# Attention scores on Trainium2: two 128-row products and a 64-row pair become three 64-row pairs

## The chip, the cores and the metric

The kernel runs on one core of one Trainium2 chip. The metric is device time in microseconds (us) of that core; a lower time is better. The kernel before takes 692.98 us, the median of three runs from 691.97 to 693.52 us.

## The reference

A block of a model with cross attention and a mixture of experts, for 2048 tokens of 256 channels and 1601 context rows of 192 channels, all in f32:

```python
def l2norm(t): return t / maximum(sqrt(sum(t * t, -1)), 1e-12)
x = stable_layernorm(layernorm(x)) ; q = x @ Wq             # 8 heads of 64 channels
k, v = split(context @ Wkv)                                # one null key and value are put in front
q = l2norm(q) * q_scale ; k = l2norm(k) * k_scale
attn = softmax(8.0 * (q @ k.T))                            # per head, 2048 x 1602
x = x + tanh(g_xattn) * stable_layernorm((attn @ v) @ Wo)
x = x + tanh(g_ffn) * expert_ffn(layernorm(x))             # one of 8 experts per token, gelu
```

What the change touches is `q @ k.T`. The kernel doesn't take it in f32: each of q and k is split into a high half in f16 and a low half in f16 (what the rounding left), and the score is the sum of three products, high by high, high by low and low by high.

## The kernel before, in words

The program has an instruction stream for each engine, written out by hand, and semaphores between them; no planner changes the order. TensorE is PE in the profile.

**Front.** A software pipeline runs over 29 tiles of 128 rows: 13 of keys and values (KT = 13, the last one has 66 rows) and 16 of queries (NT). For each tile PE turns the input (`turn`) and projects it (`project`), ScalarE (ACT) squares it and copies it out, VectorE (DVE) sums squares and forms unit rows, GpSimd (POOL) takes the inverse roots, ACT writes the high halves (`high_halves`, L565), DVE the low halves (`low_halves`, L1125). Four iterations later PE turns the halves (`turn_halves`, L758) into `bank[2]` and `bank[3]`, and ACT (`keep_turned`, L578 and L584), with DVE for queries (L1131), copies the result into `kT` or into `q_now` and `q_later`.

**What is kept.** For each pair of heads `kT` has three rows of blocks of 128 channels: low and high half of the first head on partitions 0 to 63 and 64 to 127, high and low half of the second head, and the two high halves one above the other. A query tile has, for each head, one block of 128 channels with the halves the other way round. So a 128-row matmul of the first block gives low by high plus high by low in one go, and the 64-row product of the third block gives high by high. A key tile costs 12 turning matmuls, a query tile 8.

**Attention loop.** Four blocks of 512 queries (NQB), each with 4 head pairs by 13 key tiles = 52 steps (STEPS), 208 steps in all. In a step PE issues `scores` of the step ahead (L783), then `values` of this step (L803). `scores` writes two PSUM banks of 512 columns (one `pairbank`, two of them in turn), one bank for each head; ACT turns them into probabilities (`exps`, L594); DVE adds them up for the denominators (`add_probs`, L1189). `values` multiplies f32 probabilities with 64 columns of v for each head, one head's result on PSUM partitions 0 to 63 and the other's on 64 to 127. `denominators` (L814) is of the same shape. A pair's division is on DVE (`normalise`, L1194, L1197).

**Behind the loop.** While block `it + 1` runs its first 39 steps, the functions `behind` of each engine put the output projection, two layernorms and the routing of block `it` into fixed steps: on PE `denominators` at step 2, `project_out` at 9 to 12 (L821), `turn_x2` at 26 and 29, `logits` at 32, `ranks` at 35; on DVE `output_factor` at 16; on ACT `scale_outputs` at 17 and 18 and `scale_x1` at 23 and 24 (L608); on POOL what stands between (L500, L503, L505). Each engine runs its own stream in order, so an instruction that waits holds everything behind it on that engine.

**After the loop.** The last block's epilogue, then the expert layers for 23 tiles, whose weights are loaded into the memory of `q_now`, `q_later` and `kT` when the last scores are done.

Of the kernel before, what the change touches and what calls it, by code (L numbers as in the profile page):

```python
# [7 lines left out]
ALU = mybir.AluOpType  # L8
ACT = mybir.ActivationFunctionType
AX = mybir.AxisListType  # L10
F32 = mybir.dt.float32
F16 = mybir.dt.float16
# [4 lines left out]
P = 128  # L17
# [13 lines left out]
def flamingo_block(nc, x, ctx_768, mask, g_xattn, g_ffn, g_norm, Wq, Wkv, null_kv, q_scale, k_scale,  # L31
# [3 lines left out]
    D = q_scale.shape[0]  # L35
    INNER = Wq.shape[1]
    H = INNER // D
    E, _, HID = W1.shape
    G = w_red.shape[1]
    NT = N // P  # L40
    QB = 512
    NQB = N // QB
    TQ = QB // P
    KEYS = M + 1
    KT = -(-KEYS // P)
    TAIL = KEYS - (KT - 1) * P
    CTX_TAIL = TAIL - 1
    PAIRS = H // 2
# [16 lines left out]
    with ExitStack() as ctx:  # L65
        def sb(name, shape, dt=F32):
            return ctx.enter_context(nc.sbuf_tensor(name, shape, dt))

        def sem(name):
            return ctx.enter_context(nc.semaphore(name))  # L70


        pairbank = [ctx.enter_context(nc.psum_tensor(f"pairbank{i}", [P, 1024], F32)) for i in range(2)]
        bank = [ctx.enter_context(nc.psum_tensor(f"bank{i}", [P, 512], F32)) for i in range(4)]
# [3 lines left out]
        ident16 = sb("ident16", [P, P], F16)  # L78
# [27 lines left out]

        q_now = sb("q_now", [P, H, QB], F16)
        q_later = sb("q_later", [P, NQB - 1, H, QB], F16)
        kT = sb("kT", [P, PAIRS, 3, KT * P], F16)
        v = sb("v", [P, KT, INNER])  # L110


# [4 lines left out]
        def part(n):  # L117
            used[0] += n
            assert used[0] <= REGION_COLS
            return region[:, used[0] - n:used[0]]  # L120
# [14 lines left out]
        unit = [part(INNER) for _ in range(2)]  # L135
# [3 lines left out]


        NH = 3
        halves = [part(H * D).bitcast(F16).rearrange("p (r n) -> p r n", r=PAIRS) for _ in range(NH)]
        INNER_TWO, OUTER_TWO = slice(1, 3), slice(0, 4, 3)

        def halves_of(n, hi):
            part_of = INNER_TWO if (n < KT) == hi else OUTER_TWO
            return halves[n % NH].rearrange("p r (o d) -> p r o d", o=4)[:, :, part_of, :]

        def unit_of(n):
            return unit[n % 2].rearrange("p (r i d) -> p r i d", r=PAIRS, i=2)  # L150

        def queries_of(t, i):

            block = q_now[:, :, :] if t < TQ else q_later[:, t // TQ - 1, :, :]
            return block[:, i::2, (t % TQ) * P:(t % TQ + 1) * P]

        used[0] = 0
        NP = 4
# [60 lines left out]
        def by_expert(name):  # L219
# [4 lines left out]
        lmax, score, tiemax, slot_f = (sb(n, [P, TQ]) for n in ("lmax", "score", "tiemax", "slot_f"))  # L224
# [37 lines left out]
        hi_ready, lo_ready, turned16, kept16a, kept16b = (  # L262
            sem(n) for n in ("hi_ready", "lo_ready", "turned16", "kept16a", "kept16b"))
# [34 lines left out]
        def rows_of(kt):  # L298
            return P if kt < KT - 1 else TAIL
# [13 lines left out]
        def projected_outs(half, last=False):  # L313

            if last:
                return pairbank[half][:, :].rearrange("p (t c) -> p t c", t=2)[:, :, 0:C]
            return bank[3 - half][:, :].rearrange("p (t c) -> p t c", t=2)

        def projected_out(j, last=False):
            return projected_outs(j // 2, last)[:, j % 2, :]  # L320
# [4 lines left out]
        block = ctx.enter_context(nc.Block())  # L325
# [204 lines left out]
        def _(act):  # L530
# [30 lines left out]
            def high_halves(n):  # L561
                act.wait_ge(unit_ready, n + 1)
                if n >= NH:
                    act.wait_ge(turned16, n - NH + 1)
                act.activation(halves_of(n, True), unit_of(n), ACT.Copy).then_inc(hi_ready, 1)  # L565

            def centre_x(t):
                if t == 0:
# [5 lines left out]

            def keep_turned(n):
                act.wait_ge(turned16, n + 1)
                if n < KT:
                    act.activation(kT[:, :, 0:3:2, n * P:(n + 1) * P],  # L578
                                   bank[2][:, :].bitcast(F16).rearrange("p (r o n) -> p r o n", r=PAIRS, o=2), ACT.Copy)
                    dst, src = kT[:, :, 1, n * P:(n + 1) * P], bank[3]  # L580
                else:
                    t = n - KT
                    dst, src = queries_of(t, 0), bank[2]
                act.activation(dst, src[:, 0:PAIRS * P // 2].bitcast(F16).rearrange("p (r n) -> p r n", r=PAIRS),  # L584
                               ACT.Copy).then_inc(kept16a, 1)


            def exps(blk, k):
# [42 lines left out]
            for s in range(NU + 4):  # L631
                if s < NU:
                    square(s)
                if 2 <= s < NU + 2:
                    high_halves(s - 2)
                if s >= 4:
                    keep_turned(s - 4)
                if 0 <= s - (KT - 3) < NT:
                    centre_x(s - (KT - 3))
                if s == NU - 1:  # L640
                    act.wait_ge(key_bias_ready, 1)
                    exps(0, 0)
                if s in (NU + 1, NU + 2):
                    exps(0, s - NU)
# [53 lines left out]
        def _(pe):  # L698
# [46 lines left out]
            def turn_halves(n):  # L745
                pe.wait_ge(lo_ready, n + 1)
                if n == 0:
                    pe.wait_ge(small_kept, 1)
                else:
                    pe.wait_ge(kept16a, n)  # L750
                if n > KT:
                    pe.wait_ge(kept16b, n - KT)
                places = ((0, 2, 0, 2), (2, 2, 1, 2), (1, 3, 0, 1)) if n < KT else ((0, 2, 0, 1), (2, 3, 0, 1))
                for half, to, slot, slots in places:
                    dst = bank[to][:, :].bitcast(F16)
                    for pair in range(PAIRS):
                        at = (pair * slots + slot) * P
                        last = pe.transpose(dst[:, at:at + P], halves[n % NH][:, pair, half * D:(half + 2) * D],  # L758
                                            ident16[:, :])
                last.then_inc(turned16, 1)  # L760


# [12 lines left out]
            def scores(blk, k):  # L775
                pair, kt = divmod(k, KT)
                r = rows_of(kt)
                if kt == 0 and not isinstance(blk, int):
                    pe.wait_ge(q_in[pair], blk * 16)
                pe.wait_ge(probs_ready, blk * STEPS + (k + 1))  # L780

                def score(i, order, channels, first):
                    return pe.matmul(pairbank[k % 2][0:r, i * QB:(i + 1) * QB],  # L783
                                     kT[channels, pair, order, kt * P:kt * P + r], q_now[channels, 2 * pair + i, :],
                                     start=first, stop=not first)

                for i in range(2):
                    score(i, 2 * i, slice(0, P), True)  # L790
                for i in range(2):
                    last = score(i, 1, slice(i * D, (i + 1) * D), False)
                last.then_inc(scores_ready, 1)

            def values(blk, k):
# [71 lines left out]
            def step(blk, k, nxt):  # L867
                scores(*nxt)
                values(blk, k)
                pair, kt = divmod(k, KT)  # L870
                if pair >= 1 and kt == norm_step(pair):
                    denominators(blk, pair - 1, pair == 1 and not (isinstance(blk, int) and blk == 0))
# [15 lines left out]
            for s in range(NU + 4):  # L888
# [11 lines left out]
                if s >= 4:  # L900
                    turn_halves(s - 4)
# [44 lines left out]
            last = NQB - 1  # L946
# [4 lines left out]
            for j in range(TQ):  # L951
                pe.wait_ge(attn_ready, last * PAIRS + PAIRS + 2 + j // 2)
                pe.matmul(projected_out(j, True), attnT[PAIRS - 1][:, j * P:(j + 1) * P], wo[:, PAIRS - 1, :],
                          start=False, stop=True).then_inc(y_ready, 1)
# [59 lines left out]
        def _(dve):  # L1014
# [107 lines left out]

            def low_halves(n):
                dve.wait_ge(hi_ready, n + 1)
                dve.tensor_tensor(halves_of(n, False), unit_of(n), halves_of(n, True), ALU.subtract  # L1125
                                  ).then_inc(lo_ready, 1)

            def keep_turned(n):
                t = n - KT
                dve.wait_ge(turned16, n + 1)  # L1130
                dve.tensor_copy(queries_of(t, 1),  # L1131
                                bank[3][:, 0:PAIRS * P // 2].bitcast(F16).rearrange("p (r n) -> p r n", r=PAIRS)
                                ).then_inc(kept16b, 1)

            dve.wait_ge(s_const, 1)
            copy_turned(0)
# [78 lines left out]
            def output_stats(blk, half):  # L1215
                dve.wait_ge(y_ready, blk * TQ + (2 * half + 2))
                for j in (2 * half, 2 * half + 1):
                    dve.bn_stats(bst[:, j, :], projected_out(j, isinstance(blk, int)))
                ep_link(dve.tensor_reduce(mx[:, 2 * half:2 * half + 2], projected_outs(half, isinstance(blk, int)), AX.X,
                                          ALU.max), blk)  # L1220
# [241 lines left out]
```

## Time and profile before

| | before |
|---|---|
| runs, us | 691.97, 692.98, 693.52 |
| profiled execution: span, us | 692.0 (the page gives no time around it) |
| its mean granted TensorE clock | 0.971 |
| PE busy | 649.8 us, 94% |
| DVE busy | 465.9 us, 67% |
| ACT busy | 402.4 us, 58% |
| POOL busy | 179.3 us, 26% |
| first score matmul, last value matmul | at 110 and at 551 us |

The profiled execution lies 0.98 us under the median of the three runs and within their spread. Three stretches can be told apart: the front up to about 110 us, the attention loop up to about 551 us, and the epilogue with the expert layers. In the loop the granted clock is 1.00 throughout, that is 2.4 GHz.

### The profile page before, as it was taken

The numbers are of one execution on the slowest core, as the hardware profiler recorded it, in microseconds if no ns is written. First come the engines' busy times: TensorE is split into PE (matmuls) and PEld (weight loads), VectorE is DVE, ScalarE is ACT, GpSimd is POOL, SyncE is SP. The second block draws the span as 40 slices with busy tenths as digits, with TensorE's granted clock in tenths as the row PEclk, the third lists the DMA queues.
The fourth block names the chain that finished last, engine by engine and source line by source line (L and its number), as shares of the span: only waits on it lengthen the run. The fifth ranks groups of instructions, "written<-read, shape, count | busy, mean of one in ns | idle before, by whom it ended". The sixth has DMA issues, their size and how long they took to land.

```text
span 692.0 us, 10091 instructions
## 1 busy us (share of the span) xinstructions
PE 649.8 (94%) x3107; PEld 270.5 (39%) x3108; DVE 465.9 (67%) x736; ACT 402.4 (58%) x532; POOL 179.3 (26%) x196
## 2 busy tenths in 40 slices
PE   5999999999999999999999999999999964899996
PEld 3454553222222332322242232233232233599995
DVE  2888898657876768867847978675886785033332
ACT  1588988665666556556636656655656500456652
POOL 1989995000000034030007003003503012022222
PEclk9999999999999999999999999999999975699999
DMA  8600000000000000010300001200003993423330
GB/s 230 219 2 1 1 0 2 16 1 15 16 0 16 10 7 16 1 75 18 120 15 0 15 15 61 76 0 0 0 0 124 347 328 145 123 83 102 88 89 22
DMA packets 25416, 41.52 MB, mean 60 GB/s; under 512 B 3078, under 2 KB 11495, under 8 KB 25257
## 3 DMA queue, kind: packets, MB, share of 16 engines
q1 hardware_dynamic: 21646, 34.60, 15.7%
q0 software_dynamic: 2384, 6.31, 2.5%
q10 hardware_dynamic: 1354, 0.23, 0.2%
q8 instruction: 15, 0.25, 0.2%
q14 instruction: 17, 0.13, 0.1%
HBM read 20.89 MB, written 18.02 MB: 56 GB/s over the span
## 4 chain that ended last, share of the span: by engine, by line
PE 84%; issue 4%; DVE 3%; POOL 3%; ACT 3%; DMA 2%; SPq 0%; POOLq 0%; DVEq 0%; ACTq 0%
PE bank L803 28%; PE pairbank L783 24%; PE bank L978 6%; PE pairbank L987 5%; PE bank L821 3%; PE pairbank L729 2%; PE pairbank L730 2%; PE bank L758 2%; PE pairbank L739 2%; PE pairbank L740 2%; PE bank L814 2%; DMA region<-in_L_xattn_Wkv 1%; ACT region L594 1%; PE bank L843 1%; PE pairbank L943 1%
## 5 line engine op out<-in xcount | busy, mean ns | idle before, releaser
L594 ACT ACTIVATE region<-pairbank,key_bias,sim_scale 128x1024 f32<-128x1024 f32 (+1 forms) x208 | 250.4, 1204 | 166.9 <-PE pairbank L783 161.4
L1189 DVE TENSOR_TENSOR region<-region 128x1024 f32<-128x1024 f32 (+1 forms) x176 | 216.7, 1231 | 67.5 <-ACT region L594 64.4
L803 PE MATMUL bank<-region,v 128*64 128x512 f32 (+1 forms) x832 | 224.4, 618 | 4.2 <-ACT region L594 3.8
L783 PE MATMUL pairbank<-q_now,kT 128*128 128x512 f16 (+3 forms) x832 | 193.0, 386 | 0.0
L783 PEld LDWEIGHTS pairbank<-q_now,kT 128*128 128x128 f16 (+3 forms) x832 | 46.2, 96 | 234.6 <-issue 223.0
L496 POOL TENSOR_TENSOR st_w<-st_w,minus_half 128x4 f32<-128x4 f32 x4 | 7.1, 1781 | 274.9 <-DVE st_w L1229 274.9
L803 PEld LDWEIGHTS bank<-region,v 128*64 128x64 f32 (+1 forms) x832 | 41.1, 134 | 52.2 <-issue 43.7
L1194 DVE RECIPROCAL region<-bank 128x512 f32<-128x512 f32 x15 | 50.2, 3350 | 0.0
L515 POOL DMA_INDIRECT tokens_by_expert<-rows,slot_i x16 | 21.2, 1328 | 105.9 <-DVE rows L1292 60.9
L978 PE MATMUL bank<-region 128*128 128x128 f32 x368 | 47.6, 285 | 1.2 <-DVE region L1411 0.6
L978 PEld LDWEIGHTS bank<-region 128*128 128x128 f32 x368 | 46.9, 201 | 2.9 <-issue 1.8
L679 ACT ACTIVATE region<-bank,b1t 128x128 f32<-128x128 f32 x92 | 26.4, 368 | 29.0 <-PE bank L978 28.9
L522 POOL DMA_INDIRECT out<-region x23 | 22.4, 972 | 77.0 <-DVE region L1420 77.0
L1411 DVE COPY region<-bank 128x256 f32<-128x256 f32 x23 | 9.8, 425 | 33.8 <-PE bank L968 33.8
L1186 DVE TENSOR_TENSOR region<-region 128x1024 f32<-128x1024 f32 x16 | 19.6, 1223 | 18.9 <-ACT region L594 18.9
L1417 DVE TENSOR_TENSOR region<-pairbank,kT 128x256 f32<-128x256 f32 x23 | 9.8, 425 | 33.4 <-PE pairbank L987 33.4
L1105 DVE TENSOR_REDUCE norm_sq<-region 128x8 f32<-128x512 f32 x29 | 19.8, 683 | 16.6 <-ACT region L554 16.4
L554 ACT ACTIVATE region<-pairbank 128x512 f32<-128x512 f32 x29 | 17.8, 613 | 22.0 <-PE pairbank L730 19.2
L729 PE MATMUL pairbank<-region 128*128 128x512 f32 x52 | 26.9, 598 | 2.3 <-DVE region L1093 1.4
L479 POOL TENSOR_TENSOR inv_norm<-norm_sq,minus_half 128x8 f32<-128x8 f32 x16 | 26.7, 1667 | 1.3
L730 PE MATMUL pairbank<-region 65*128 65x512 f32 x52 | 26.6, 592 | 0.0
L758 PEld LDWEIGHTS bank<-ident,region 128*128 128x128 f16 x284 | 16.8, 97 | 21.6 <-DVE region L1125 14.3
(215 smaller groups left out, 732.1 us busy)
## 6 DMA issues: line engine op xcount, KB each, us to landing
tokens_by_expert<-empty_rows SPq DMA_DIRECT2D x8, 1285.0 KB, 17.8
region<-tokens_by_expert SPq DMA_DIRECT2D x23, 257.0 KB, 2.7
q_now<-q_later SPq DMA_DIRECT2D x12, 256.0 KB, 2.2
rows<-in_x SPq DMA_DIRECT2D x4, 512.0 KB, 9.3
w_first<-in_L_ffn_W SPq DMA_DIRECT2D x1, 2048.0 KB, 13.0
q_later<-in_L_ffn_W SPq DMA_DIRECT2D x1, 2048.0 KB, 7.5
kT<-in_L_ffn_W SPq DMA_DIRECT2D x2, 1024.0 KB, 15.1
q_later<-in_L_ffn_W SPq DMA_DIRECT2D x1, 1024.0 KB, 5.0
```

What stands on the lines that cost most here:

```text
L479: pool.tensor_tensor(inv_norm[b][:, :], norm_sq[b][:, :], minus_half[:, 0:H], ALU.pow).then_inc(scale_ready, 1)
L594: act.activation(probs[k % NP][0:r, :], pairbank[k % 2][0:r, :], ACT.Exp, bias=key_bias[0:r, kt:kt + 1], scale=sim_scale[0:r, :]).then_inc ...
L679: act.activation(hT[b % 2][:, m * P:(m + 1) * P], bank[2 + b % 2][:, m * P:(m + 1) * P], ACT.Gelu, bias=b1t[:, bass.ds(e * HC + m, 1)]).th ...
L729: pe.matmul(pairbank[b][:, cols], chunk1T[b], wkv1[:, cols], start=True, stop=False)
L730: last = pe.matmul(pairbank[b][:, cols], chunk2T[b][0:C2 + 1, :], wkv2[0:C2 + 1, cols], start=False, stop=True)
L758: last = pe.transpose(dst[:, at:at + P], halves[n % NH][:, pair, half * D:(half + 2) * D], ident16[:, :])
L783: return pe.matmul(pairbank[k % 2][0:r, i * QB:(i + 1) * QB], kT[channels, pair, order, kt * P:kt * P + r], q_now[channels, 2 * pair + i, ...
L803: last = pe.matmul(bank[pair % 2][i * D:(i + 1) * D, :], v[0:r, kt, h * D:(h + 1) * D], probs[k % NP][0:r, i * QB:(i + 1) * QB], start=(kt ...
L978: last = pe.matmul(bank[2 + b % 2][:, m * P:(m + 1) * P], w1_now[b % 2][:, c, m * P:(m + 1) * P], xsT[b % 2][:, c * P:(c + 1) * P], start= ...
L987: last = pe.matmul(pairbank[b % 2][:, HID:HID + C], hT[b % 2][:, m * P:(m + 1) * P], w2[m][:, bass.ds(e * C, C)], start=(m == 0), stop=(m ...
L1189: dve.tensor_tensor(acc[0:r, :], acc[0:r, :], probs[k % NP][0:r, :], ALU.add).then_inc(psum_added, 1)
L1194: dve.reciprocal(rden, bank[2][:, :]).then_inc(rden_ready, 1)
```

## The change

`kT` keeps two blocks instead of three for each pair: the high halves of both heads (first head on partitions 0 to 63, second on 64 to 127) and the low halves of both. Queries are kept in the same way: block `2 * pair` has the pair's high halves, block `2 * pair + 1` its low halves. All three products are then 64-row matmuls, one for each head, on partitions 0 to 63 and on 64 to 127. A step has six score matmuls instead of four, each with its own weight load. The halves lie in plain order in `halves`, so that `high_halves` and `low_halves` write 512 columns in a row; a key tile is turned by 8 matmuls instead of 12, and ACT copies 512 columns twice instead of 1024 and 512. The number of semaphore increments and what is waited for stay as they are.

```diff
-        kT = sb("kT", [P, PAIRS, 3, KT * P], F16)
+        kT = sb("kT", [P, PAIRS, 2, KT * P], F16)
...
-        halves = [part(H * D).bitcast(F16).rearrange("p (r n) -> p r n", r=PAIRS) for _ in range(NH)]
+        halves = [part(H * D).bitcast(F16).rearrange("p (o n) -> p o n", o=2) for _ in range(NH)]
+        HIGH, LOW = 0, 1
...
-        def queries_of(t, i):
+        def queries_of(t, half):
-            return block[:, i::2, (t % TQ) * P:(t % TQ + 1) * P]
+            return block[:, half::2, (t % TQ) * P:(t % TQ + 1) * P]
...
+        def turned_half(half):
+            return bank[2 + half][:, 0:PAIRS * P // 2].bitcast(F16).rearrange("p (r n) -> p r n", r=PAIRS)
...
-                act.activation(halves_of(n, True), unit_of(n), ACT.Copy).then_inc(hi_ready, 1)
+                act.activation(halves[n % NH][:, HIGH, :], unit[n % 2], ACT.Copy).then_inc(hi_ready, 1)
...
             def keep_turned(n):
                 act.wait_ge(turned16, n + 1)
+                high = turned_half(HIGH)
                 if n < KT:
-                    act.activation(kT[:, :, 0:3:2, n * P:(n + 1) * P],
-                                   bank[2][:, :].bitcast(F16).rearrange("p (r o n) -> p r o n", r=PAIRS, o=2), ACT.Copy)
-                    dst, src = kT[:, :, 1, n * P:(n + 1) * P], bank[3]
+                    act.activation(kT[:, :, HIGH, n * P:(n + 1) * P], high, ACT.Copy)
+                    act.activation(kT[:, :, LOW, n * P:(n + 1) * P], turned_half(LOW), ACT.Copy).then_inc(kept16a, 1)
...
-                places = ((0, 2, 0, 2), (2, 2, 1, 2), (1, 3, 0, 1)) if n < KT else ((0, 2, 0, 1), (2, 3, 0, 1))
-                for half, to, slot, slots in places:
+                for half in (HIGH, LOW):
                     for pair in range(PAIRS):
-                        at = (pair * slots + slot) * P
-                        last = pe.transpose(dst[:, at:at + P], halves[n % NH][:, pair, half * D:(half + 2) * D],
-                                            ident16[:, :])
+                        last = pe.transpose(turned_half(half)[:, pair, :],
+                                            halves[n % NH][:, half, pair * P:(pair + 1) * P], ident16[:, :])
...
-                for i in range(2):
-                    score(i, 2 * i, slice(0, P), True)
-                for i in range(2):
-                    last = score(i, 1, slice(i * D, (i + 1) * D), False)
+                terms = ((HIGH, HIGH), (HIGH, LOW), (LOW, HIGH))
+                for n, (of_key, of_query) in enumerate(terms):
+                    for i in range(2):
+                        channels = slice(i * D, (i + 1) * D)
+                        last = pe.matmul(pairbank[k % 2][0:r, i * QB:(i + 1) * QB],
+                                         kT[channels, pair, of_key, kt * P:kt * P + r],
+                                         q_now[channels, 2 * pair + of_query, :],
+                                         start=(n == 0), stop=(n == len(terms) - 1))
                 last.then_inc(scores_ready, 1)
```

## Rows read from the trace of the kernel before

**Rows 1.** The page: busy time of the engines; the chain's shares by engine.

```profile
PE 649.8 (94%) x3107; PEld 270.5 (39%) x3108; DVE 465.9 (67%) x736; ACT 402.4 (58%) x532; POOL 179.3 (26%) x196
...
PE 84%; issue 4%; DVE 3%; POOL 3%; ACT 3%; DMA 2%; SPq 0%; POOLq 0%; DVEq 0%; ACTq 0%
```

**Rows 2.** Busy time by window: stretch, length, engines, clock, DMA share, GB/s.

```profile
68.59:85.38 16.79, 16.23 (x100) 8.61 (x101) 13.51 (x24) 16.42 (x29) 15.21 (x16) 1.00 0.01 1
140.00:170.00 30.00, 30.00 (x131) 6.69 (x130) 21.01 (x16) 19.05 (x16) 0.00 (x0) 1.00 0.03 9
```

**Rows 3.** Timeline of PE, one step: start, length, line, names, shape, count.

```profile
302.13 0.39 PE L783 MATMUL pairbank<-q_now,kT 128*128 128x512 f16 x1
302.35 0.38 PE L783 MATMUL pairbank<-q_now,kT 128*128 128x512 f16 x1
302.66 0.39 PE L783 MATMUL pairbank<-q_now,kT 64*128 64x512 f16 x2
302.98 0.65 PE L803 MATMUL bank<-region,v 128*64 128x512 f32 x2
...
304.00 0.39 PE L783 MATMUL pairbank<-q_now,kT 128*128 128x512 f16 x1
```

**Rows 4.** Timeline of the weight loads (PEld) in that step.

```profile
302.12 0.11 PEld L783 LDWEIGHTS pairbank<-q_now,kT 128*128 128x128 f16 x2 [0.81 <-issue]
302.66 0.10 PEld L783 LDWEIGHTS pairbank<-q_now,kT 64*128 64x128 f16 x2 [0.42 <-issue]
```

**Rows 5.** Timeline of PE where the denominators follow the values.

```profile
155.41 0.60 PE L803 MATMUL bank<-region,v 128*64 128x512 f32 x2
155.84 0.60 PE L814 MATMUL bank<-region,ones 128*64 128x512 f32 x2
156.27 0.60 PE L814 MATMUL bank<-region,ones 128*64 128x512 f32 x2
```

**Rows 6.** Timeline of PE where scores follow the output projection.

```profile
235.82 0.38 PE L821 MATMUL bank<-wo,region 128*128 128x256 f32 x1
236.04 0.38 PE L783 MATMUL pairbank<-q_now,kT 128*128 128x512 f16 x1
...
236.56 0.39 PE L783 MATMUL pairbank<-q_now,kT 64*128 64x512 f16 x2
```

**Rows 7.** The chain that ended last, steps 16 to 24 of one block.

```profile
251.81 1.21 ACT region L594
...
255.57 1.26 POOL region L500
...
271.58 1.10 ACT region L594
```

**Rows 8.** Waits of PE over the loop: for whom, us in total, times, longest.

```profile
PE bank L803 <- ACT region L594: 3.8, 4, 1.2
```

**Rows 9.** The chain that ended last, in the front.

```profile
31.40 0.67 PE bank L758 x12
...
48.75 0.67 PE bank L758 x12
...
65.09 0.91 ACT kT L578
66.01 0.49 ACT kT L584
...
74.46 0.86 PE pairbank L739 x2
...
77.35 0.86 PE pairbank L739 x2
...
88.00 0.86 PE pairbank L739 x2
...
92.98 0.86 PE pairbank L739 x2
```

More of the change, by code:

```diff
@@ L141, in flamingo_block @@
         NH = 3
-        halves = [part(H * D).bitcast(F16).rearrange("p (r n) -> p r n", r=PAIRS) for _ in range(NH)]
[L143 to L150, printed above, removed]
-        def queries_of(t, i):
+        halves = [part(H * D).bitcast(F16).rearrange("p (o n) -> p o n", o=2) for _ in range(NH)]
+        HIGH, LOW = 0, 1
+        def queries_of(t, half):
             block = q_now[:, :, :] if t < TQ else q_later[:, t // TQ - 1, :, :]
-            return block[:, i::2, (t % TQ) * P:(t % TQ + 1) * P]
+            return block[:, half::2, (t % TQ) * P:(t % TQ + 1) * P]
         used[0] = 0
@@ L576, in keep_turned @@
                 act.wait_ge(turned16, n + 1)
+                high = turned_half(HIGH)
                 if n < KT:
-                    act.activation(kT[:, :, 0:3:2, n * P:(n + 1) * P],
-                                   bank[2][:, :].bitcast(F16).rearrange("p (r o n) -> p r o n", r=PAIRS, o=2), ACT.Copy)
-                    dst, src = kT[:, :, 1, n * P:(n + 1) * P], bank[3]
-                else:
[L582 to L585, printed above, removed]
+                    act.activation(kT[:, :, HIGH, n * P:(n + 1) * P], high, ACT.Copy)
+                    act.activation(kT[:, :, LOW, n * P:(n + 1) * P], turned_half(LOW), ACT.Copy).then_inc(kept16a, 1)
+                else:
+                    act.activation(queries_of(n - KT, HIGH), high, ACT.Copy).then_inc(kept16a, 1)
             def exps(blk, k):
@@ L752, in turn_halves @@
                     pe.wait_ge(kept16b, n - KT)
-                places = ((0, 2, 0, 2), (2, 2, 1, 2), (1, 3, 0, 1)) if n < KT else ((0, 2, 0, 1), (2, 3, 0, 1))
-                for half, to, slot, slots in places:
-                    dst = bank[to][:, :].bitcast(F16)
+                for half in (HIGH, LOW):
                     for pair in range(PAIRS):
-                        at = (pair * slots + slot) * P
-                        last = pe.transpose(dst[:, at:at + P], halves[n % NH][:, pair, half * D:(half + 2) * D],
-                                            ident16[:, :])
+                        last = pe.transpose(turned_half(half)[:, pair, :],
+                                            halves[n % NH][:, half, pair * P:(pair + 1) * P], ident16[:, :])
                 last.then_inc(turned16, 1)
@@ L780, in scores @@
                 pe.wait_ge(probs_ready, blk * STEPS + (k + 1))
[L782 to L785, printed above, removed]
-                for i in range(2):
-                    score(i, 2 * i, slice(0, P), True)
-                for i in range(2):
-                    last = score(i, 1, slice(i * D, (i + 1) * D), False)
+                terms = ((HIGH, HIGH), (HIGH, LOW), (LOW, HIGH))
[6 more added lines that the diff above has]
+                                         start=(n == 0), stop=(n == len(terms) - 1))
                 last.then_inc(scores_ready, 1)
@@ L1124, in low_halves @@
                 dve.wait_ge(hi_ready, n + 1)
-                dve.tensor_tensor(halves_of(n, False), unit_of(n), halves_of(n, True), ALU.subtract
+                dve.tensor_tensor(halves[n % NH][:, LOW, :], unit[n % 2], halves[n % NH][:, HIGH, :], ALU.subtract
                                   ).then_inc(lo_ready, 1)
@@ L1130, in keep_turned @@
                 dve.wait_ge(turned16, n + 1)
-                dve.tensor_copy(queries_of(t, 1),
-                                bank[3][:, 0:PAIRS * P // 2].bitcast(F16).rearrange("p (r n) -> p r n", r=PAIRS)
-                                ).then_inc(kept16b, 1)
+                dve.tensor_copy(queries_of(t, LOW), turned_half(LOW)).then_inc(kept16b, 1)
             dve.wait_ge(s_const, 1)
```

## The prediction, made before the changed kernel was run

> **What bounds the kernel now.** I read the page first: PE is busy in 94% of the span and the chain that ended last runs through PE for 84% [rows 1], so it is TensorE's own order of work that has to get shorter. Then the busy time by window: in an undisturbed stretch of the loop PE is busy for 30.00 of 30 us, DVE for 21.0 and ACT for 19.1 [rows 2], so the other engines have about a third of their time to spare there. Then the waits of PE over the whole loop: 3.8 us in four waits, the longest 1.2, so three of about 1.2 and a short one [rows 8]. So nearly every step is as long as what PE puts into it, and I went to the timeline of PE in one step.
>
> A step is 1.87 us long (302.13 to 304.00) [rows 3]. Seen by the starts of its matmuls: 0.22 us from the first 128-row product to the second, 0.31 to the 64-row pair, 0.32 to the values, and 1.02 for the values until the next step. All these products stream 512 columns. What 512 columns take when nothing disturbs them is seen in the denominators that follow the values: their f32 products come as records of two passes, 0.43 apart, so 0.215 for a pass [rows 5]. The 0.22 is this time and the first product's own weight load; 0.31 and 0.32 are about 0.1 longer. These two are the places where the shape of the tiles changes: 128 rows by 128 columns, then 64 by 128, then 128 by 64. The same is seen from the other side where scores follow the output projection, which also has 128 by 128: the first score product comes 0.22 after the last projection product, with no extra tenth, and then 0.52 (0.21 and 0.31) pass to the 64-row pair [rows 6]. So a change of shape costs 0.095 us (0.31 less 0.215), and a step has three of them now.
>
> **The change part by part.**
>
> *The scores.* Six 64-row products replace two of 128 rows and a pair of 64 rows. The pair of before is recorded under one start, two products in the time of one [rows 3], and its loads, two in 0.10 us, start with it [rows 4]. So six products are three pairs and three times 512 columns, as now. What changes is the shape: values to 64 rows, 64 rows to values, and nothing between; one of three changes goes. If pairs follow each other as plainly as other products of one shape, a step's scores last 0.22 + 0.215 + 0.32 us to the values, where now they last 0.22 + 0.31 + 0.32: 0.095 us less.
>
> What no row shows is a 64-row pair right behind a 64-row pair, each with new weights. Bounds for that boundary: 0.215 from below, since 512 columns take that in every row and nothing speaks for less; 0.31 from above, the change of shape, where the loads come only when the products before have drained (they start 0.54 behind the first loads, together with their products [rows 3, 4]). I take 0.215. The nearest row is that of the denominators: also two products side by side, one for each half of the array, right behind another such pair, with new weights for each, and there the boundary costs nothing [rows 5]. Between the two 128-row products, too, both weight loads are done 0.11 us after the first began, 0.12 before the second product starts, so the second load runs beside the first product on the same rows [rows 3, 4]. Two more loads and two more products per step cost issue time only if PE can't issue them in time: in the front 12 loads and 12 products go out in 0.67 us [rows 9], and six of each here have 0.76.
>
> The step then lasts 1.775 us. Where PE did the background work of the block before (output projection, turning, logits, ranks), the scores come out of a 128 by 128 shape. There the old order entered free of charge and changed once; the new one changes on entry and then not: no gain. By the code that is 4 + 2 + 1 + 1 = 8 steps in each of three blocks, and two at the start of the loop, 26 steps. The other 182 gain 0.095 each: 17.3 us.
>
> *What is given back.* In three blocks PE waits for ACT about 1.2 us each [rows 8]. The chain shows for what: from the exponentials of step 16 (251.81) through the POOL's work on the residual (255.57) to the exponentials of step 24 (271.58) [rows 7], 20 us of latency on ACT, POOL and DVE that does not get shorter. All that PE saves in scores 17 to 25, and in the next step, where ACT has to catch up, becomes a longer wait: 10 steps by three blocks by 0.095 = 2.9 us. 14.4 us are left in the loop.
>
> Elsewhere the others keep up: a stretch of sixteen steps that needs 21.0 us of DVE and 19.1 of ACT [rows 2] gets 28.5 instead of 30 us. If that cover were gone, 0.095 a step would be lost with it, nothing more.
>
> *The front.* A key tile is turned by 8 products instead of 12: 12 take 0.67 us on the chain, so 4 are 0.22. In the stretch from 31.40 to 48.75, where the turnings stand on the chain, that is five tiles, 1.1 us. ACT copies 512 and 512 columns for a key tile instead of 1024 and 512: 0.91 and 0.49 become 0.49 twice [rows 9], 0.42 less. That counts where ACT is the bound: from 68.6 to 85.4 it is busy 16.4 of 16.8 us [rows 2], while queries are projected and the last keys turned, at 2.89 us a tile (74.46 to 77.35); without key tiles a query tile takes 2.49 (half of 88.00 to 92.98) [rows 9]. Four tiles by 0.40 and a fifth at half of it, 1.8 us, and 0.4 for the one key tile whose copies stand on the chain at 65.09. Sum 3.3 us. From below this is 0, if DVE or POOL take the bound at once; from above 3.9, five whole tiles and two on the chain. I keep 3.3, as the query tiles behind show the pace that the others can hold. Halves written in one run instead of strided: cost and gain nil, the same 512 columns.
>
> *After the loop* nothing changes; it moves forward as a whole.
>
> The sum: 14.4 + 3.3 = 17.7 us less than the profiled execution's 692.0, so 674.3. That execution lies 0.98 under the median of the runs, so on the median's scale 675.3 us.
>
> **The rivals.**
>
> *A row group can't take new weights while it multiplies.* Then each boundary between pairs is like the change of shape now, 0.31. The scores last 0.31 + 0.31 + 0.32 = 0.94 instead of 0.85 to 0.86: 0.085 more in 182 steps, and 0.195 in the 26 that also change on entry (0.095 + 0.94 against 0.52 + 0.32), 20.6 us; the 30 steps under the long chain give 2.6 back, the front 3.3. 14.7 us slower, 707.7. It decides from one point: with an excess of g at each boundary the kernel gains 17.7 - 356 g us (two boundaries, 178 steps), so from g = 0.050 us on it is slower. For it: the loads of the 64-row pair do start late in the row at hand. Against it: they stand behind a change of shape there, and the two other kinds of boundary show no excess [rows 4, 5]. The Trainium skill has this rule, in "TensorE: Matmul & The Clock Gate", Part 3 (packing small matmuls, the mechanism): weight loads overlap matmuls in flight only where their row groups differ. By that rule the time would be this rival's; the trace disagrees for the full array, where a load on the same rows runs beside the product.
>
> *Only one load runs ahead.* The second head's load stands behind the first head's product in the order; if it can't pass it, the second of each pair trails by its load, about 0.09 us [rows 4], which is paid once a step, before the values. Then 182 steps gain next to nothing, 26 lose 0.09, 2.4 us, and the front remains: about 691.5. Against it: the pair of before has both loads out together with its products [rows 4].
>
> *Another engine takes the bound*, and less of the 14.4 us arrives: DVE with its share of 70% would have to be late by whole steps; I give this and other part gains 680 to 689.
>
> **How the numbers follow.** The forecast 0.74, with its own range 671 to 679 (the 2.9 us not given back, or the front at 0 to 3.9); part gains 0.07; one load ahead 0.08; row groups blocked 0.11. The range 670 to 689 leaves the last two out, 0.19. A difference of 0.2% (1.4 us) is about what this measurement can tell from none. Faster: 0.74 + 0.07 and a little of the third case, 0.82; same: most of that case, 0.06; slower: 0.12.
>
> **What would show it.** In the timeline of PE a step with three 64-row pairs at starts 0, 0.22 and 0.44, values at 0.76, steps of 1.77 us; weight loads of the second and third pair well ahead of their products. After the output projection the first pair should come 0.31 behind, and those steps be as long as now. PE's three waits for the exponentials should grow from 1.2 to about 2 us. In the front, key turnings of 0.45 us and ACT's copies of 0.49 twice. Boundaries of 0.27 us or more between pairs would make the prediction wrong, and so would a step that is shorter but waits for DVE or ACT.

## The result and the profile after

The changed kernel takes 673.96 us, the median of four runs (673.12 to 675.75), beside 692.48 us (690.83 to 693.52), now also of four runs, for the kernel before: a ratio of 0.974 with a 95% interval from 0.972 to 0.977. Forecast were 675.3 us.

The page of the changed kernel, with span, busy time and the chain by engine:

```profile
span 672.7 us, 10819 instructions
PE 626.8 (93%) x3471; PEld 266.8 (40%) x3472; DVE 466.4 (69%) x736; ACT 396.7 (59%) x532; POOL 177.0 (26%) x196
...
PE 71%; POOL 12%; issue 6%; DVE 5%; ACT 3%; DMA 2%; DVEq 0%; POOLq 0%; SPq 0%; ACTq 0%
```

PE has 23 us less to do [rows 1]. The chain runs through POOL for 12% instead of 3%, but that share alone shows no new bound: of the two kernels below that have one part of the change each, the one with the front of before has 12% too, and the one with the new front has 3%. The span is 19.2 us shorter (692.0 and 672.7 are rounded). The first score matmul starts 2.4 us earlier (107.7 against 110.1 us), the loop from the first score matmul to the last is 16.0 us shorter (423.2 against 439.2), and the rest, 0.8 us, is the stretch after the loop, which the change doesn't touch.

One step in the timeline of PE, by starts, shows the main part of it:

```profile
292.15 0.39 PE L777 MATMUL pairbank<-q_now,kT 64*128 64x512 f16 x2
292.38 0.38 PE L777 MATMUL pairbank<-q_now,kT 64*128 64x512 f16 x2
292.59 0.38 PE L777 MATMUL pairbank<-q_now,kT 64*128 64x512 f16 x2
292.90 0.65 PE L791 MATMUL bank<-region,v 128*64 128x512 f32 x2
...
293.91 0.39 PE L777 MATMUL pairbank<-q_now,kT 64*128 64x512 f16 x2
```

Three pairs stand 0.23 and 0.21 apart, the values follow 0.31 later; from the first score product to the values it is 0.75 us where it was 0.85 [rows 3], and the next step starts after 1.76 instead of 1.87 us. The weight loads of that step:

```profile
292.15 0.11 PEld L777 LDWEIGHTS pairbank<-q_now,kT 64*128 64x128 f16 x4 [0.81 <-issue]
```

Four loads, those of two pairs, are done 0.11 us after the first began. The second pair's products start at 292.38, so its weights were loaded while the first pair was multiplying on the same rows.

Where the scores follow the output projection the order pays on entry:

```profile
227.02 0.38 PE L809 MATMUL bank<-wo,region 128*128 128x256 f32 x1
227.34 0.39 PE L777 MATMUL pairbank<-q_now,kT 64*128 64x512 f16 x2
...
228.09 0.65 PE L791 MATMUL bank<-region,v 128*64 128x512 f32 x2
```

0.32 us from the last projection product to the first pair, where it was 0.22 [rows 6], and 0.75 from there to the values.

PE's waits over the loop (for whom, us in total, times, longest), of the kernel after:

```profile
PE bank L791 <- ACT region L588: 6.9, 10, 1.8
```

They were 3.8 us in four waits [rows 8]. And the chain in the same steps of the same block as before:

```profile
245.92 0.57 ACT region L595
...
246.56 1.15 POOL region L497
...
257.12 1.96 POOL st_d L502
...
261.51 1.08 ACT region L602 x2
262.59 1.10 ACT region L588
...
263.73 1.08 PE bank L791 x4
```

From POOL's first multiplication to the exponentials of step 24 it takes 16.03 us (246.56 to 262.59); it was 16.01 [rows 7]. This part of the program hasn't become any faster, PE only comes to it earlier.

### The profile page after: what moved, and what is told of

The parts are those of the page before. It is cut to its first block, busy times and chain, and to the rows that moved or that the text cites. A ratio compares the mean times of both kernels' runs of the same rounds, so it can differ in the third digit from the quotient of the medians.

```text
span 672.7 us, 10819 instructions
## 1 busy us (share of the span) xinstructions
PE 626.8 (93%) x3471; PEld 266.8 (40%) x3472; DVE 466.4 (69%) x736; ACT 396.7 (59%) x532; POOL 177.0 (26%) x196
## 4 chain that ended last, share of the span: by engine, by line
PE 71%; POOL 12%; issue 6%; DVE 5%; ACT 3%; DMA 2%; DVEq 0%; POOLq 0%; SPq 0%; ACTq 0%
PE bank L791 26%; PE pairbank L777 19%; PE bank L966 6%; PE pairbank L975 6%; POOL inv_norm L476 4%; PE bank L809 3%; PE pairbank L723 2%; POOL region L497 2%; PE pairbank L724 2%; PE bank L802 2%; POOL rows L500 2%; POOL norm_sq L467 2%; ACT region L588 1%; DMA region<-in_L_xattn_Wkv 1%; DVE region L1175 1%
## 5 line engine op out<-in xcount | busy, mean ns | idle before, releaser
L777 PE MATMUL pairbank<-q_now,kT 64*128 64x512 f16 (+1 forms) x1248 | 171.0, 380 | 0.0
L777 PEld LDWEIGHTS pairbank<-q_now,kT 64*128 64x128 f16 (+1 forms) x1248 | 44.7, 95 | 174.6 <-issue 139.2
L512 POOL DMA_INDIRECT tokens_by_expert<-rows,slot_i x16 | 19.6, 1226 | 103.6 <-DVE rows L1278 59.3
L809 PE MATMUL bank<-wo,region 128*128 128x256 f32 x96 | 23.9, 392 | 0.0
```

Source lines behind the costliest of these rows:

```text
L777: last = pe.matmul(pairbank[k % 2][0:r, i * QB:(i + 1) * QB], kT[channels, pair, of_key, kt * P:kt * P + r], q_now[channels, 2 * pair + of ...
L809: last = pe.matmul(projected_out(j), attnT[pair][:, j * P:(j + 1) * P], wo[:, pair, :], start=(pair == 0), stop=(pair == PAIRS - 1))
```

## The experiments

My theory: a step is shorter because one change of the tiles' shape is gone, and this alone is the loop's gain; the front adds its own, smaller part; the latency chain through POOL gives part of it back. Rivals: the gain hangs on the new layout; ACT is too slow in the steps where PE waits; the shorter order of products is an accident of the order in which they are issued.

**The loop alone.**

```diff
# kernel before; score(), then unused, goes too
-                for i in range(2):
-                    score(i, 2 * i, slice(0, P), True)
-                for i in range(2):
-                    last = score(i, 1, slice(i * D, (i + 1) * D), False)
+                low, high = slice(0, D), slice(D, P)
+                for n, term in enumerate(((1, 1), (0, 2), (0, 2))):
+                    for i, order in enumerate(term):
+                        channels = (low, high)[i]
+                        last = pe.matmul(pairbank[k % 2][0:r, i * QB:(i + 1) * QB],
+                                         kT[channels, pair, order, kt * P:kt * P + r], q_now[channels, 2 * pair + i, :],
+                                         start=(n == 0), stop=(n == 2))
```

> The front and the stored halves of the kernel before, with three 64-row pairs in the loop (the third pair repeats the second's key block, so one of the three products is taken twice and one left out; the work is the same). Shape-change theory: the first score matmul starts at 110 us as before, a step is 1.763 us, the loop is 16 us shorter, so about 676.5 us. Rival, that the new layout of keys and queries brings the gain: 1.87 us a step and 692 us.

677.44 us, a ratio of 0.982 (0.978 to 0.986) to the kernel before. Its score matmuls run from 110.7 to 533.8 us: a late start like that of the kernel before, and 423.1 us for the loop, as in the changed kernel. So the three pairs bring the loop's whole gain with the old layout as well.

**The front alone.**

```diff
# kernel before
-                places = ((0, 2, 0, 2), (2, 2, 1, 2), (1, 3, 0, 1)) if n < KT else ((0, 2, 0, 1), (2, 3, 0, 1))
+                places = ((0, 2, 0, 1), (2, 3, 0, 1))
...
-                    act.activation(kT[:, :, 0:3:2, n * P:(n + 1) * P], ...)      # 1024 columns
-                    dst, src = kT[:, :, 1, n * P:(n + 1) * P], bank[3]
+                    act.activation(kT[:, :, 0, n * P:(n + 1) * P], ...)          # 512 columns
+                    dst, src = kT[:, :, 2, n * P:(n + 1) * P], bank[3]
...
-                    last = score(i, 1, slice(i * D, (i + 1) * D), False)
+                    last = score(i, 2 * i, slice(i * D, (i + 1) * D), False)
```

> The loop of the kernel before with the front's savings only: a key tile is turned by 8 matmuls and copied in 512 and 512 columns; the third block of keys isn't written, and the 64-row pair reads the other blocks (high by high is left out). If the gains of front and loop add up: the loop starts at about 107.7 us, 2.4 us earlier, steps stay at 1.87 us, about 690 us. If the front's gain hangs on the new layout or is lost before the loop: 692.5 us.

689.83 us, a ratio of 0.9975 (0.9952 to 0.9998). Scores run from 108.1 to 547.3 us: the loop lasts 439.2 us as before, and starts 2.1 us earlier. The two parts add up: 2.06 and 16.08 are 18.1, of the 18.5 us by which the changed kernel's last score matmul is earlier.

**All six products head by head.**

```diff
# changed kernel
-                for n, (of_key, of_query) in enumerate(terms):
-                    for i in range(2):
+                for i in range(2):
+                    for n, (of_key, of_query) in enumerate(terms):
```

> The changed kernel with the same six score matmuls in another order: the three of the first head, then the three of the second. If two products run at once only when they follow each other in the order, five times 0.216 us stand one behind the other instead of two: values 1.17 us after the first score matmul instead of 0.75, a step of 2.18 us, less the 6.6 us of waiting that this hides, about 757 us. If TensorE takes products of the free half ahead of waiting ones, 674 us.

676.06 us in its one run, far from 757; here my expectation fell and the rival stood. The timeline of PE in one step:

```profile
302.85 0.40 PE L777 MATMUL pairbank<-q_now,kT 64*128 64x512 f16 x2
...
303.61 0.65 PE L791 MATMUL bank<-region,v 128*64 128x512 f32 x2
```

Two products are recorded under one start, 0.40 us for both, and the values start 0.76 us after the first, against 0.75 in the changed kernel. The records don't name the head, but two products of one head write the same bank and use the same rows, and with only neighbours in the order overlapping the six would have taken 1.17 us (four boundaries of 0.216 and 0.31 to the values), all one behind the other still longer. So the second head's first product, fourth in the order, has started beside the first. The gain doesn't hang on how the code alternates the heads.

**The consumers of the chain one step later.** What follows the residual is moved from its steps by one: on ACT `scale_x1` from 23 and 24 to 24 and 25, and so with `turn_x2`, `keep_x2T`, `logits`, `choose`, `ranks`, `gate_exps` and `place`; the statistics on DVE stay at 20 and 21.

```diff
# changed kernel, ACT; PE and DVE in the same way
-                if k in (23, 24):
-                    scale_x1(blk, range((k - 23) * 2, (k - 23) * 2 + 2))
+                if k in (24, 25):
+                    scale_x1(blk, range((k - 24) * 2, (k - 24) * 2 + 2))
```

> The changed kernel with all that follows the residual (scaling, turning, logits, ranks, placing) one step later on each engine. If the 20 us chain through POOL gives back the savings of 10 steps in each of three blocks, a step later (1.76 us) takes most of the 2.2 us of waiting in each block: about 5 us less, 669 us. Rival, that ACT itself is too slow in those steps: the wait moves with the work and the time stays at 674 us.

671.97 us, a ratio of 0.973 (0.970 to 0.977), and a loop of 422.1 us: 1.0 us less than in the changed kernel, not 5. Neither expectation met it. The waits of PE over the loop say why:

```profile
PE bank L791 <- DVE region L1183: 3.0, 3, 1.0
PE bank L791 <- ACT region L588: 2.7, 7, 0.6
```

The waits for ACT shrink from 6.9 to 2.7 us, so they were the chain's and not ACT's own; but a wait of 1.0 us in each block has appeared for DVE, for the division of the first pair (L1183). The chain of this kernel shows how it comes about:

```profile
256.87 1.96 POOL st_d L502
...
260.10 3.36 DVE region L1180
...
263.48 0.70 DVE region L1183
...
264.23 1.10 PE bank L791 x4
```

DVE waits for POOL at step 21, and the reciprocal of step 22 (3.36 us), for whose result the values of the third pair are waiting, stands behind that wait in DVE's stream and starts only at 260.10 us. The chain has a second way to PE, which the first one had hidden.

**The statistics behind the division.** So on DVE `x1_deviation` goes from step 20 to 22, behind the division, `x1_factor` from 21 to 24, and the rest later still:

```diff
# changed kernel, DVE; ACT: scale_x1 at 27, 28; PE: turn_x2 at 28, 32; the rest one or two steps later, place stays at 37
-                if k == 20:
+                if k == 22:
                     x1_deviation(blk)
-                if k == 21:
+                if k == 24:
                     x1_factor(blk)
```

> The changed kernel with the second layernorm's statistics on DVE moved behind the division of the first pair (from steps 20 and 21 to 22 and 24) and all that follows moved to later steps (scaling on ACT from 23 and 24 to 27 and 28). If the chain through POOL gave the savings back by way of DVE, which stands in it and reaches the division late, no engine waits at length for POOL now: the loop loses most of the 6.9 us of waiting, about 5.5 us less than the changed kernel, 668 us. If the wait belongs to ACT's own work, it moves along: 672 to 674 us.

667.28 us, a ratio of 0.965 (0.961 to 0.969). The loop is 417.6 us long, 5.6 less than that of the changed kernel; expected were 5.5. PE's waits for ACT over the loop:

```profile
PE bank L791 <- ACT region L588: 1.5, 7, 0.3
```

**Two steps at a time.** If the shape's change is what costs, it can come half as often: scores of two steps, then values of two steps.

```diff
# changed kernel, PE
+            def two_steps(first, second, third):
+                scores(*second)
+                scores(*third)
+                for at in (first, second):
+                    values(*at)
+                    sums(*at)          # denominators, where they were
...
-                step(0, k, (0, k + 1))
-                gate_matrix(k)
+                two_steps((0, k), (0, k + 1), (0, k + 2))     # for every second k
+                gate_matrix(k + 1)
```

> The changed kernel with two steps at a time on PE: scores, scores, values, values, so that a shape change comes half as often. Shape-change theory: two steps take 3.27 us instead of 3.526 (0.09 less on the way out of the scores, 0.10 on the way back, 0.06 of the first weight loads), 104 times, less what the POOL chain takes back (15 of them): about 23 us less, 651 us. Rival, that the exponentials then come too late for the second values: the step stays at 1.76 us with waits for ACT, 674 us or more.

652.80 us, a ratio of 0.946 (0.942 to 0.949). The timeline of PE:

```profile
290.56 1.47 PE L777 MATMUL pairbank<-q_now,kT 64*128 64x512 f16 x12
291.96 1.94 PE L791 MATMUL bank<-region,v 128*64 128x512 f32 x8
293.83 1.47 PE L777 MATMUL pairbank<-q_now,kT 64*128 64x512 f16 x12
```

Two steps take 3.27 us (290.56 to 293.83), as expected, where two of the changed kernel take 3.53. What in a change of shape costs the tenth these runs don't separate: at each of them the weight loads, too, begin only with the products behind it [rows 4], and that comes half as often in this kernel as well.

**Both together.** The edits of the last two experiments in one kernel.

> Two steps at a time on PE and the later places together. Two steps at a time left 9.7 us of waiting for ACT in the loop; if that is the same chain, about 7 of it go: 646 us. If the shorter steps leave ACT or DVE no time for the moved work, the waits come back elsewhere: 653 us.

645.75 us, a ratio of 0.935 (0.931 to 0.938) to the kernel before: the fastest of these kernels, and the expected 646. The waits of PE in it:

```profile
PE bank L791 <- ACT region L588: 3.5, 6, 0.7
PE pairbank L777 <- ACT region L588: 2.3, 6, 0.6
```

**Less work for POOL in the front.**

```diff
# changed kernel, POOL
-                if n < KT:
-                    link(pool.tensor_tensor(inv_norm[b][:, :], norm_sq[b][:, :], minus_half[:, 0:H], ALU.pow))
-                    pool.tensor_tensor(row_scale[b], ..., ALU.mult).then_inc(scale_ready, 1)      # 128x512
-                else:
-                    pool.tensor_tensor(inv_norm[b][:, :], ..., ALU.pow).then_inc(scale_ready, 1)
+                pool.tensor_tensor(inv_norm[b][:, :], ..., ALU.pow).then_inc(scale_ready, 1)
```

DVE then forms the rows of key tiles with the operation that it has for query tiles; it takes 0.68 us as the replaced one did.

> The changed kernel without POOL's 1.2 us multiplication for each key tile (the scales of queries and keys are left out; DVE scales key rows as it does query rows). If POOL became the bound of the front from 60 us on and took the missing 0.9 us of the forecast, the loop starts 1 to 2 us earlier than at 107.7 us. If DVE, ACT or the waits between the engines bound it there, it starts at 107.7 as before.

672.68 us in one run; scores start at 106.4 us, 1.3 earlier than in the changed kernel. In the six profiled kernels whose front is that of the changed kernel they start between 107.5 and 108.4 us. These six differ only ahead of the first query projection: from there to the seventh each takes 15.34 to 15.35 us, and this kernel takes 14.91. The busy time by window (stretch, its length, PE, PEld, DVE, ACT, POOL, clock, DMA share, GB/s), first of the changed kernel:

```profile
57.00:77.00 20.00, 17.94 (x82) 8.81 (x82) 16.74 (x33) 17.41 (x35) 18.90 (x17) 1.00 0.01 1
```

and of this one:

```profile
56.00:76.00 20.00, 18.62 (x95) 9.53 (x94) 15.26 (x35) 18.13 (x36) 15.57 (x14) 1.00 0.00 1
```

POOL was busy for 18.9 of 20 us and is now for 15.6, and PE does more in the same time. POOL had as little room in the kernel before: 18.85 of 20 us from 57 to 77, of which [rows 2] show only the end.

## Why the prediction was right, and where it missed

**The boundary between two pairs** was the open term, 0.215 to 0.31 us. It is 0.21 to 0.23 in the rows after, so the value taken from the denominators [rows 5] holds for 64-row pairs too. The rival with blocked row groups is out: it asked for 0.31 at each boundary. The rule of the Trainium skill beside it (weight loads overlap matmuls in flight only where their row groups differ) isn't borne out: four loads for two row groups are done 0.12 us before the second pair begins. The rival with one load ahead is out as well; head by head, the order least in its favour, moves the values by 0.01 us.

**The gain of a step** was put at 0.095 and is 0.106 (1.869 to 1.763 us, the medians of the starts of 208 steps). The term that was mis-sized is the way out to the values: I kept 0.32 us, and it is 0.31. My reading, which no run tests: in the old order the 64-row pair stood behind a change of shape and waited for its own weights, about 0.01 us; its products are recorded with 0.39 us there, and the third pair of the new order, whose weights are loaded ahead, with 0.38. With 0.106 the loop's sum is 152 by 0.106 = 16.1 us, and 16.0 were measured, where the forecast had 14.4.

**The 26 steps without gain** are there: entry 0.32 us, as said, and the step as long as before. Behind the first output projection of that block the scores of two successive steps start 3.68 us apart now (227.34 to 231.02 us), and 3.69 before (236.04 to 239.72). Of those behind the epilogue's work the logits' step gains most, 0.03 us.

**What is given back** was right in size: ten steps in three blocks. From score step 17 to step 27 of this block PE takes 21.05 us (243.70 to 264.74), and took 21.03 before. The waits for ACT have grown by 3.1 us, from 3.8 to 6.9; with 0.106 a step, thirty steps are 3.2. The form differs a little: beside the long wait, now 1.8 us, there are two short ones in each block, where I expected one of 2. That it is the chain's latency and not ACT's throughput is shown by the experiment with the statistics behind the division: with later places for the consumers, and the same work on ACT, 5.6 us of the loop disappear, more than the 3.1 that were given back. The prediction named ACT as the way by which the chain reaches PE; the first try of moving it showed that DVE's division is another, and that I had overlooked it.

**The front** was put at 3.3 us and brought 2.4 (2.1 in the experiment with the front alone). The part up to 53 us is nearly as forecast, 1.0 instead of 1.1 us; the chain of the kernel after has

```profile
31.50 0.45 PE bank L749 x8
...
47.95 0.45 PE bank L749 x8
...
61.23 1.68 POOL inv_norm L471
...
65.04 1.75 POOL inv_norm L471
```

four tiles in 16.45 us, where it was 17.35 [rows 9], 0.22 a tile. What failed is the step behind it: 1.8 us for the stretch with queries and the last keys and 0.4 for the copies at 65 us, since "the query tiles behind show the pace that the others can hold". The first query projection starts 1.03 us earlier (67.56 against 68.59 us), no more than was gained by 53 us, so in these two profiles the copies brought nothing. From there to the seventh it takes 15.35 us instead of 16.79: 1.44 and not 1.8. The chain printed here runs through POOL from 60 us on, and POOL's share of a key tile is larger than that of a query tile by the multiplication of 1.2 us. The lower bound had named POOL, and the value taken had not allowed for it. That the chain runs there doesn't show POOL to be the limit, as in the kernel with the front alone it runs through PE in that stretch, at the same 15.34 us. The experiment with less work for POOL shows POOL's part: without the multiplication the stretch takes 14.91 us, 1.88 less than before, about the forecast 1.8. Ahead of it that one run is 0.8 us earlier, in a part where kernels with one and the same front lie 0.9 us apart; so whether POOL also took the 0.4 of the copies stays open.

**After the loop** no change was expected. From the start of the last score matmul to the end of the span it is 142.6 us before and 141.8 after. In the other profiled kernels, none of which touches that stretch, it lasts from 139.2 (two steps at a time) to 143.1 us (both edits together). So the 0.8 us are within what one execution differs from another there.

**The total** came out closer than its terms, by luck: 0.9 us missing in the front and 1.6 us more in the loop cancel in part. The forecast also set the profiled execution's span directly against the median of the runs. After the change the profiled execution took 674.6 us with a span of 672.7, so 1.9 us lie around the span; the medians of the two kernels differ by 18.5 us and the spans by 19.2.

## What to carry to other kernels

Read the boundary between two products, not only their lengths: where the shape of the tiles changes from one matmul to the next, this kernel lost 0.1 us each time, and grouping products of one shape gave 16 us and then another 21. And when a bound is shortened, follow the chains whose latency doesn't scale with it: their consumers have to move to later steps, on every engine by which the chain comes back, or the gain is waited away there.

## What the runs showed of the hardware that was not expected

Two 64-row products on different rows run at once even if three products of the same row group stand one behind the other in the program: head by head, the step is 1.770 us instead of 1.763. The same section of the Trainium skill ("TensorE: Matmul & The Clock Gate", Part 3) says that matmuls start in program order; in that kernel the values start 0.76 us after the first product, and not 1.17, so the products haven't started in the order of the kernel's code. Two things speak against a reordering in the build. Built from that code, TensorE's instruction stream still has the three products of rows 0 to 63 ahead of the three of rows 64 to 127. And in the trace the second product of a pair starts 0.010 us behind the first (median of all steps), where it is 0.003 in the changed kernel, so the two streams aren't the same. So in this run TensorE itself started a product ahead of others that stand before it, and the sentence that each engine runs its own stream in order doesn't hold there for products on different rows.
